# 54 dummy matmuls ahead of the first tile, 16 behind each tower, and one diagonal copy moved ahead of the tower

### What is the reference?

```python
e  = stack([tbl_f[ids[:, f]] for f in range(26)], axis=1)        # 512 x 26 x 32, float32
x1 = einsum('bik,bjk,hij->bhk', e,  e, W1) + b1[None, :, None]   # 128 channels
x2 = einsum('bik,bjk,hij->bhk', x1, e, W2) + b2[None, :, None]
z  = concatenate([x1, x2], axis=1).sum(-1)                       # 512 x 256
h  = concatenate([z, dense_ctx], axis=1)                         # 512 x 272
h  = maximum(h @ W_top1 + b_top1, 0)                             # 512 x 512
h  = maximum(h @ W_top2 + b_top2, 0)                             # 512 x 256
y  = h @ W_top3                                                  # 512 x 1
```

### Which lines change?

Ahead of the first tile 54 dummy matmuls stand in the place of 13. Between tiles, 16 dummy matmuls follow each tower directly in TensorE's program, instead of 13 that waited for the third of the next tile's four product parts. On ScalarE, the copy of part 1 of the next tile's diagonal stands ahead of `hidden` instead of behind it.

```diff
-    WARM, WARM_HD, WARM_TILE = 14, 5, 13
+    WARM, WARM_HD, WARM_FIRST, WARM_TILE = 14, 5, 54, 16
...
             weight_transposes(0, EARLY)
-            warm_up(WARM_TILE)
+            warm_up(WARM_FIRST)
 
             for t in range(TILES):
 
-                if t:
-                    pe.wait_ge(prod_ready, NP * t + NP - 1)
-                    warm_up(WARM_TILE, H2[1])
                 pe.wait_ge(diag_ready, NP * (t + 1))
                 pe.wait_ge(prod_ready, NP * (t + 1))
...
                 cin(t)
                 tower(t)
+                if t + 1 < TILES:
+                    warm_up(WARM_TILE, H2[1])
...
                 z_rows(t)
+                if t + 1 < TILES:
+                    diagonal(t + 1, 1)
                 hidden(t)
                 if t + 1 < TILES:
-                    for n in range(1, NP):
+                    for n in range(2, NP):
                         diagonal(t + 1, n)
```

### Where does the old version spend its time?

One profiled execution on the slowest core, in us unless ns is written; L12 is line 12 of the kernel. 1 busy time (PEld: TensorE's weight loads), 2 busy tenths in 40 slices (PEclk: granted clock), 3 DMA queues, 4 the chain that ended last, 5 costly groups with the idle time before them and its releaser, 6 DMA issues.

```text
span 188.3 us, 3123 instructions
## 1 busy us (share of the span) xinstructions
PE 164.9 (88%) x1278; PEld 152.8 (81%) x1278; DVE 75.0 (40%) x185; ACT 77.3 (41%) x192; POOL 106.1 (56%) x110
## 2 busy tenths in 40 slices
PE   6699986029999989969999999699999969999995
PEld 6666656029999889949998999599899949998994
DVE  6885727589423083065209201930910170000001
ACT  2077856052245660156456202855540265552012
POOL 4877877778877777777777777777760000000000
PEclk9999999555558999996999999999999999999999
DMA  5981011100001001010101101110100000000000
GB/s 113 335 260 15 10 16 14 14 14 10 3 14 17 13 12 17 14 14 11 17 14 14 15 13 14 14 17 11 17 14 0 0 5 2 0 3 0 0 3 0
DMA packets 5889, 5.14 MB, mean 27 GB/s; under 512 B 3025, under 2 KB 5201, under 8 KB 5746
## 3 DMA queue, kind: packets, MB, share of 16 engines
q0 software_dynamic: 3328, 1.71, 6.4%
q1 hardware_dynamic: 2546, 3.23, 5.7%
HBM read 4.93 MB, written 0.00 MB: 26 GB/s over the span
## 4 chain that ended last, share of the span: by engine, by line
PE 69%; POOL 14%; ACT 7%; issue 6%; DMA 2%; DVE 1%
PE bank L234 18%; POOL gathered L207 14%; PE bank L259 12%; PE bank L241 12%; ACT xdiag L356 5%; PE bank L261 4%; PE bank L256 4%; PE bank L285 4%; PE bank L219 3%; PE bank L224 3%; PE bank L273 2%; PE bank L269 2%; PE bank L277 2%; DMA gathered<-in_tbl,ids_sb 1%; DMA ids_sb<-in_ids 1%
## 5 line engine op out<-in xcount | busy, mean ns | idle before, releaser
L207 POOL DMA_INDIRECT gathered<-in_tbl,ids_sb x104 | 105.4, 1014 | 33.1 <-issue 31.4
L234 PE MATMUL bank<-xdiag,prodx 128*127 128x108 f32 x256 | 39.4, 302 | 9.9 <-ACT xdiag L356 9.6
L234 PEld LDWEIGHTS bank<-xdiag,prodx 128*127 128x127 f32 x256 | 34.7, 211 | 10.4 <-ACT xdiag L356 10.4
L241 PE MATMUL bank<-xdiag,xy 128*99 128x36 f32 x256 | 28.4, 261 | 0.0
L356 ACT COPY xdiag<-xy 32x288 f32<-32x288 f32 (+2 forms) x64 | 25.0, 390 | 8.1 <-DVE xy L507 7.3
L366 ACT COPY tx<-bank 127x432 f32<-127x432 f32 x32 | 16.6, 518 | 27.9 <-PE bank L234 27.9
L241 PEld LDWEIGHTS bank<-xdiag,xy 128*99 128x99 f32 x256 | 27.9, 183 | 0.0
L224 PE MATMUL bank<-ident 128*128 128x128 f32 x142 | 21.3, 318 | 6.7 <-DVE prodx L520 4.6
L224 PEld LDWEIGHTS bank<-ident 128*128 128x128 f32 x142 | 20.3, 231 | 8.2 <-DVE prodx L520 5.5
L532 DVE TENSOR_SCALAR h1s<-bank,bt 128x128 f32<-128x128 f32 x8 | 2.8, 351 | 59.3 <-PE bank L277 59.0
L259 PE MATMUL bank<-tx,cx 127*128 127x128 f32 x208 | 23.9, 275 | 0.0
(11 more groups left out here) (59 smaller groups left out, 143.5 us busy)
## 6 DMA issues: line engine op xcount, KB each, us to landing
gathered<-in_tbl,ids_sb POOLq DMA_INDIRECT x104, 2.4
tx<-in_L_rec_W SPq DMA_DIRECT2D x1, 1088.0 KB, 9.0
wt<-in_W_top SPq DMA_DIRECT2D x2, 512.0 KB
tx<-in_L_rec_W SPq DMA_DIRECT2D x1, 576.0 KB, 6.3
w1raw<-in_L_rec_W SPq DMA_DIRECT2D x1, 338.0 KB, 3.0
ids_sb<-in_ids SPq DMA_DIRECT2D x1, 52.0 KB, 2.1
dense_t<-in_dense_ctx SPq DMA_DIRECT2D x1, 32.0 KB, 8.9
wt1d<-in_W_top SPq DMA_DIRECT2D x1, 32.0 KB
```

Of the source, the lines that this page charges most:

```text
L207: pool.indirect_dma_start(gathered[:, t, f, :], None, tables[f], bass.IndirectOffsetOnAxis(ids_sb[:, t, f:f + 1], axis=0)).then_inc(gather ...
L234: mx = nc.tensor.matmul(bank[n % 3][0:XR, i * NX:(i + 1) * NX], px[:, s, :], d[:, s, :], start=True, stop=True)
L241: my = nc.tensor.matmul(bank[YB + n % 2][0:YR, i * NY:(i + 1) * NY], x[:, s, NC:XYW], at(d, s * NX + NAB, (J, G), (1, JY)), start=True, st ...
```

### What were the times without the change?

| what | value |
|---|---|
| median of 3 runs | 188.83 us (187.51 to 189.4) |
| profiled execution: its own time, span | 190.09 us, 188.3 us |
| granted TensorE clock, mean of the profiled execution | 0.927 |
| TensorE busy | 164.9 us (88%) |
| VectorE busy | 75.0 us (40%) |
| ScalarE busy | 77.3 us (41%) |
| GpSimd busy | 106.1 us (56%) |

### Faster or slower?

The kernel now needs 5.5% less time.

The changed kernel took 177.84 us (median of four executions, 177.74 to 179.94) against 188.94 us before (187.51 to 189.4): a ratio of 0.9451, 95% interval 0.9365 to 0.9537. The profiled execution took 177.74 us, its span is 175.9 us.

A forecast was written before the change was run, and what follows sets the result against it. The prediction took TensorE to bound the kernel at the first tile, at half clock, and in the three passages between tiles. Gains of 5.7 us and 4.5 us, together 10.2 us, gave 178.6 us; range 176.5 to 182.5 us.

The forecast's parts named there:

- The dummies fit into the wait and hold the clock: Ahead of the first tile: 54 dummies end at about 41.2 us, when its operands arrive, cost nothing and keep the clock.
- VectorE's additions cap the gain in the first tile: First tile: weight transposes wait for VectorE's additions until 49.33 us, then end near 51.5 us instead of 57.3 us; gain 5.7 us.
- Passages of 3.8 us set by the dummies, 4.5 us gained in all: Between tiles: sixteen dummies (3.8 us) set each passage; gain 2.5 us at the first, 1.0 us at each other.
- The clock might fall again in the new wait: First tile: a fall in the new 1.7 us wait for VectorE's additions would give the range's upper end, 182.5 us.
- The danger that the dummies run at half clock: Ahead of the first tile: dummies at 0.47 us each end near 54 us, about 197 us in all; slower: 0.02.

### Why was the prediction right?

The main cause of the gain: 54 dummies keep TensorE busy until the first tile's operands arrive, so its granted clock stays at 1.00 (2.4 GHz) where it had fallen to 0.50 (1.2 GHz). The stretch from the first moments (the first tile's matmuls) to the fifth of its eight units takes 9.9 us instead of 16.0 us. With these dummies alone that stretch was 9.83 us and the kernel took 183.17 us against 188.01 us; with everything else changed but only 13 dummies there, the stretch took 15.98 us at 0.50 again and the kernel 183.98 us. The second cause is the passage between tiles, 3.6 us instead of 4.8 us (6.2 us in the first, whose dummies had run in part at half clock). "Main" and "second" are read from the stages of the profiled executions, 6.9 us and 5.0 us; in the medians of the runs with one part alone it is 4.8 us and 4.0 us, too close to rank.

- **The dummies fit into the wait and hold the clock.** Right. They took 12.06 us, a little less than the 12.7 us forecast. They end 0.8 us after the operands are ready, because those came 1.5 us earlier than in the profiled execution of before (39.61 us, not 41.10 us). It costs nothing, as VectorE's additions into the CIN weights release TensorE only later. Why the operands came earlier is open, and it need not be chance: they were ready at 39.6 to 40.0 us in all four traces with 54 dummies, at 41.1 and 41.7 us in the two with 13.
- **VectorE's additions cap the gain in the first tile.** Right: TensorE waited for them anew, and VectorE's share of the chain that ended last rose from 1% to 6%. They ended at 47.8 us and not at 49.3 us, so the wait was 1.0 us instead of 1.7 us. From first moments to fifth unit the gain was 6.1 us, and 0.75 us more from the earlier start, against a forecast of 5.7 us. The surplus is the earlier data: with additions that end at 49.3 us the fifth unit, which began 2.5 us behind them, would have begun near 51.8 us instead of 50.28 us, a gain of 5.3 us (an estimate from these rows). So this term came out above its forecast for a reason that the forecast didn't have.
- **Passages of 3.8 us set by the dummies, 4.5 us gained in all.** Right: they took 3.6 us, and the three gave 5.0 us. The dummies set them, as forecast; the last copy ended 0.4 us earlier. Of the old passages the forecast named only ScalarE's twelve copies as what set their 4.8 us. With one copy group put back behind the hidden layer, each passage was indeed 4.8 us again, with a 1.05 us wait for ScalarE, and the kernel took 183.5 us. But in the kernel before, the 13 dummies, which had waited 1.54 us for VectorE, ended within 0.1 us of these copies (123.10 and 123.17 us in the second passage): both had to go, and both did. Of the 2.6 us gained at the first passage, 1.3 us were a fall of the clock that only this one of the three passages had. (The forecast's 6.3 us for it run to 89.47 us, the end of the dummies' row; the first moments began at 89.31 us, which makes 6.2 us.)
- **The clock might fall again in the new wait.** It didn't in the profiled execution, where TensorE waited 1.01 us. It did in the kernel with the copy put back, where the same wait happened to be 1.40 us: the sixteen weight transposes behind it took 3.6 us there instead of 2.4 us. One of the changed kernel's four executions took 179.94 us at a mean clock of 0.99; a fall of this kind would explain it, but no trace of it was taken.
- **The danger that the dummies run at half clock** did not arise: the clock was at 1.00 when they began, and they kept it there.

The predicted sum was 10.2 us and the measured one 11.1 us, in the medians. The profiled spans differ by 12.4 us, since the profiled execution of before lies 1.2 us above its median. So the time came out nearer (177.84 us against 178.6 us) than the terms did: they were read from an execution longer than the median, and taken from the median; each was too small by 0.5 to 1.2 us for the pair of profiles, and the two errors partly cancel. To that extent the nearness is luck; the mechanism is not. Executions of the kernel before differ with the clock: of seven in the experiments, the longest (189.47 us) had a mean granted clock of 0.927, the two shortest (186.5 us) 0.944 and 0.945.

### What carries over to other kernels?

Where TensorE waits for a load ahead of its main work, look at the granted clock behind the wait: here a wait of 9.6 us cost 5 to 6 us more in the work that followed. Dummy matmuls that fill such a wait cost nothing as long as something later is waited for anyway, and their number is read from the wait and the time of one. Between stages look for everything that ends near the same time (here, the copies on ScalarE and the dummies that waited for VectorE) and take all of it away. And don't take the dummies out because the wait has grown short: without them a wait of 3.2 us in each passage cost 41 us in all. Whether fewer than 16 would do there was not run.

### What did the runs show of the hardware?

**The clock fell at waits, also at short ones, but the length of a wait alone did not decide.** Every fall in these six traces follows a wait of TensorE of 1.40 us or more. In the kernel before, TensorE ended its dummies at 31.53 us and the clock fell near the end of the first stretch here; in the first passage, it fell after the work had resumed (stretches of the kernel before: the idle time ahead of the first tile, then the wait and the dummies of passage 1; the granted clock is the third figure from the end).

```profile
31.53:34.00 2.47, 0.00 (x0) 0.00 (x0) 2.47 (x2) 0.84 (x2) 1.86 (x3) 0.96 0.14 13
34.00:36.00 2.00, 0.00 (x0) 0.00 (x0) 0.95 (x1) 0.00 (x0) 1.39 (x3) 0.50 0.05 8
...
83.10:84.67 1.57, 0.04 (x1) 0.00 (x0) 1.49 (x7) 1.48 (x4) 1.27 (x2) 1.00 0.12 20
84.67:86.00 1.33, 1.32 (x7) 1.33 (x8) 1.14 (x4) 1.27 (x5) 1.02 (x2) 0.62 0.09 14
86.00:87.00 1.00, 1.00 (x7) 1.00 (x6) 0.00 (x0) 0.96 (x3) 0.69 (x2) 0.50 0.03 3
```

The same wait of 1.54 us brought it down in the first of three passages before, and with the 54 dummies alone in the third of three; in the other four passages of these two kernels it stayed at 1.00. Six waits of about 1.0 us in four traces did not bring it down. Nor did one of 2.22 us early in the kernel with the passages changed alone: behind it TensorE ran 18 records in 5.86 us, and the next 18 of the same shape, with no wait ahead, in 5.76 us.

```profile
8.55 5.86 PE L306 MATMUL bank<-w1s,tx 128*128 128x370 f32 x18 [2.22 <-DVE w1s L442]
14.25 5.76 PE L306 MATMUL bank<-w1sb,tx 128*128 128x370 f32 x18
```

What decides beside the length, no run here shows. The Trainium skill, in "TensorE: Matmul & The Clock Gate", section "HAM oscillation — how this bites in real kernels", describes loops whose waits throttle the clock again, so that each round starts cold; the kernel without dummies in the passages is such a loop: the clock fell at each of its three waits of 3.2 us.

**TensorE was busy for 24.5 us and the clock did not come back.** Without the passage dummies the second tile's moments kept TensorE busy from 79.5 to 104 us at a granted clock of 0.50; it rose only near 110 us, in the CIN's matmuls that followed (0.91 on average from 109 to 115 us). The Trainium skill, in "TensorE: Matmul & The Clock Gate", section "What's actually happening", says that the default state is throttled and activity releases the throttle. The two levels agree with the rows here; a release by these 24.5 us of activity does not show in them. Why the moments didn't lift the clock, no run here shows.
